# Second mixture of experts over a ranked list of experts, with registers read a position ahead

**Profile.** How to read it: one execution, slowest core, us unless ns; L and a number is a source line. 1 busy time by engine, 2 the same in 40 slices (tenths; PEclk the granted TensorE clock), 3 DMA queues, 4 the chain that set the end, 5 groups by cost and what they waited for, 6 DMA issues and landing times. The chain is left out here.

```text
span 909.2 us, 13301 instructions
## 1 busy us (share of the span) xinstructions
PE 758.6 (83%) x4016; PEld 556.3 (61%) x4039; DVE 481.9 (53%) x1302; ACT 275.6 (30%) x575; POOL 120.4 (13%) x123
## 2 busy tenths in 40 slices
PE   4767879998999899989999899777788468869990
PEld 3333336686678667865768799646445234668880
DVE  5888884245433543351162222368969985523345
ACT  1466544514351435123022122101036440112320
POOL 4000001010101010105024000260000000500004
PEclk9999999999999999999999999988889778989995
DMA  9900001000300030003126525330002000196612
GB/s 348 371 13 0 0 1 47 0 1 1 139 1 1 0 140 1 1 1 138 40 88 220 197 110 200 110 129 1 0 1 93 0 1 1 58 336 220 221 35 86
DMA packets 31155, 76.20 MB, mean 84 GB/s; under 512 B 2938, under 2 KB 21507, under 8 KB 27139
## 3 DMA queue, kind: packets, MB, share of 16 engines
q1 hardware_dynamic: 29186, 70.34, 21.5%
q0 software_dynamic: 1920, 5.25, 1.8%
HBM read 60.52 MB, written 15.06 MB: 83 GB/s over the span
## 5 line engine op out<-in xcount | busy, mean ns | idle before, releaser
L1393 PE MATMUL mps<-q_T,ff_w 128*128 128x128 f32 x800 | 99.4, 282 | 9.5 <-issue 9.4
L1393 PEld LDWEIGHTS mps<-q_T,ff_w 128*128 128x128 f32 x800 | 96.9, 197 | 15.4 <-issue 14.4
L1712 PE MATMUL gps<-ff_w,att_T 128*128 128x256 f32 x400 | 92.7, 381 | 0.1
L1393 PE MATMUL mps<-normed_T,ff_w 128*128 128x512 f32 (+1 forms) x288 | 82.9, 443 | 2.7 <-DVE normed_T L837 2.7
L1393 PE MATMUL mps<-ff_w,arena 128*128 128x256 f32 x360 | 79.0, 381 | 4.3 <-ACT arena L570 4.3
L1712 PEld LDWEIGHTS gps<-ff_w,att_T 128*128 128x128 f32 x400 | 73.4, 191 | 9.0 <-ACT att_T L737 0.5
L1393 PEld LDWEIGHTS mps<-ff_w,arena 128*128 128x128 f32 x360 | 68.2, 190 | 14.2 <-ACT arena L570 5.4
L1471 PE MATMUL gps<-graph 128*128 128x512 bf16 (+1 forms) x342 | 63.9, 318 | 14.6 <-DVE graph L907 9.4
L1171 DVE TENSOR_SCALAR att_T<-mps,moe_b 128x128 f32<-128x128 f32 x100 | 32.5, 348 | 74.3 <-PE mps L1393 74.3
L1393 PEld LDWEIGHTS mps<-normed_T,ff_w 128*128 128x128 f32 x288 | 44.8, 193 | 39.8 <-issue 36.2
L737 ACT ACTIVATE att_T<-mps,moe_b 128x128 f32<-128x128 f32 x100 | 33.3, 365 | 110.7 <-PE mps L1393 110.7
(11 more groups left out here) (343 smaller groups left out, 1194.9 us busy)
## 6 DMA issues: line engine op xcount, KB each, us to landing
ff_w<-in_moe_w SPq DMA_DIRECT2D x16, 1024.0 KB, 7.0
ff_w<-in_moe_w SPq DMA_DIRECT2D x32, 512.0 KB, 5.6
ff_w<-in_ff_w SPq DMA_DIRECT2D x8, 1024.0 KB, 11.9
expert_out<-arena SPq DMA_DIRECT2D x36, 128.0 KB, 1.7
mix_w<-in_mix_w SPq DMA_DIRECT2D x4, 1024.0 KB, 4.9
expert_in<-arena SPq DMA_DIRECT2D x1, 3456.0 KB, 25.8
expert_out<-arena SPq DMA_DIRECT2D x1, 3456.0 KB, 30.3
graph<-expert_in SPq DMA_DIRECT2D x1, 2432.0 KB, 10.8
```

The costliest lines, as they stand in the source:

```text
L1393: ins = pe.matmul(out[:, c:c + w], lhsT, rhs[:, c:c + w], start=(n == 0), stop=(n == len(pairs) - 1))
L1712: ins = pe.matmul(gps[:, 512:512 + D], hid_chunk[:, j, :], wd[:, j, :], start=(j == 0), stop=(j == J - 1))
```

**Old kernel.**

| what | value |
|---|---|
| time, median of 3 | 911.03 us (910.99 to 914.13) |
| the profiled execution, its span | 910.98 us, 909.2 us |
| TensorE, VectorE, ScalarE, GpSimd busy | 758.6, 481.9, 275.6, 120.4 us |
| 800 to 820 us: TensorE busy, granted clock, DMA share | 14.42 us of 20, 0.83, 0.96 |
| 820 to 840 us: the same | 19.93 us of 20, 1.00, 0.68 |
| 860 to 880 us: the same | 20.00 us of 20, 1.00, 0.10 |

**Computes.**

```python
gate_logits = x @ gate_w + gate_b                 # 625 x 16
topk_vals, topk_idx = jax.lax.top_k(gate_logits, 2)
topk_w = jax.nn.softmax(topk_vals, axis=-1)
h = jax.nn.relu(jnp.einsum('bsh,ehf->bsef', x, w1) + b1)
expert_out = jnp.einsum('bsef,efh->bseh', h, w2) + b2
sel = jnp.take_along_axis(expert_out, topk_idx[:, :, :, None], axis=2)
moe = jnp.sum(topk_w[..., None] * sel, axis=2)
y = x + moe
return (y - mean(y)) / sqrt(var(y) + 1e-5) * gamma + beta
```

**Patch.** In the second mixture an expert without tokens no longer gets a chunk, apart from the first four experts, which always run. VectorE ranks the others: `rank_i` holds, for each position, a number of chunks and an expert. The loop runs over positions: the first four, then four or eight (`quads` is 2 when more than 12 experts are on the list, else 1), then four; a position past the list runs one chunk with expert 0. All engines wait for the list (`order_ready`) before the second mixture's experts. In both mixtures each engine reads the registers of the next position inside the chunk loop, in every chunk. The rows are loaded in groups with other bounds (chunks up to 10 in the second group, before up to 5), and the last group is issued after the second expert's stores. ScalarE and VectorE address the bias by a register. ScalarE's and VectorE's loops are changed as TensorE's is; they read two registers a position.

```diff
-HEAD = NT + 1
+HEAD = 2 * NT + 1
...
+RING = 4
...
-            def load_expert(e):
+            def load_expert(u, e):
-                half = slice(e % 4 // 2 * KD * H1, (e % 4 // 2 + 1) * KD * H1)
-                sp.dma_start(ff_w1[:, e % 2, half], t["moe1_w1"][e]).then_inc(S["expert_loaded%d" % (e % 4)], 16)
+                half = slice(u // 2 * KD * H1, (u // 2 + 1) * KD * H1)
+                sp.dma_start(ff_w1[:, u % 2, half], t["moe1_w1"][bass.ds(e, 1)][0]).then_inc(S["expert_loaded%d" % u], 16)
...
+            def load_ranked(u, p):
+                load_expert(u, sp.value_load(rank_i[0:1, 1, bass.ds(p, 1)], min_val=0, max_val=E1 - 1))
...
-                for c0, c1, name in row_groups(m):
+                def load_rows(c0, c1, name):
                     sp.dma_start(x_all[m][:, c0 * D:c1 * D].rearrange("p (c d) -> p c d", d=D),
                                  xs[c0 * P:c1 * P].rearrange("(c p) d -> p c d", p=P)).then_inc(S[name], 16)
+                for group in row_groups(m)[:2]:
+                    load_rows(*group)
...
+                if m == 0:
+                    for e in range(E0):
+                        store_chunks(chunk_i[0:1, e:e + 1])
+                        if e + 2 < E0:
+                            load_ff(DEPTH + e + 2, t["moe0_w1"][e + 2], t["moe0_w2"][e + 2])
+                        elif e + 2 == E0:
+                            load_ff(DEPTH + E0, t["mix1_w1"], t["mix1_w2"])
+                        if e == 1:
+                            load_rows(*row_groups(m)[2])
+                else:
+                    sp.wait_ge(S["order_ready"], 1)
+                    for u in range(RING):
+                        store_chunks(chunk_i[0:1, u:u + 1])
+                        load_ranked(u, RING + u)
+                        if u == 1:
+                            load_rows(*row_groups(m)[2])
+                    quads = sp.value_load(quads_i[0:1, 0:1], min_val=1, max_val=E1 // RING - 2)
+                    with sp.Fori(0, quads) as q:
+                        for u in range(RING):
+                            store_chunks(rank_i[0:1, 0, bass.ds(q * RING + (RING + u), 1)])
+                            load_ranked(u, q * RING + (2 * RING + u))
+                    for u in range(RING):
+                        store_chunks(rank_i[0:1, 0, bass.ds(quads * RING + (RING + u), 1)])
...
+            link(pool.iota(chunk_from[:], pattern=[[0, E1], [P, NT]], base=0, channel_multiplier=0, allow_small_or_imprecise_dtypes=True))
+            link(pool.memset(chunk_from[:, 0:RING, 0:1], -1.0))
...
+                counted = exceeds[:, 0:experts, 1 - m:NT]
+                link(dve.tensor_tensor(counted, tokens_n[:, 0:experts, None].broadcast_to([P, experts, NT - 1 + m]),
+                                       chunk_from[:, 0:experts, 1 - m:NT], ALU.is_gt))
...
+                if m == 1:
+                    square = [P, E1, E1]
+                    rank, filled = a[:, 1, :], exceeds[:, :, 0]
+                    same = flat(x_mix[:])[:, 0:E1 * E1].rearrange("p (k e) -> p k e", e=E1)
+                    taken = flat(x_mix[:])[:, E1 * E1:3 * E1 * E1].rearrange("p (v k e) -> p v k e", k=E1, e=E1)
+                    dve.tensor_copy(rank_values[:, 0, :], chunk_n[:])
+                    dve.tensor_tensor(rank_values[:, 1, :], iota_f[:], filled, ALU.mult)
+                    dve.tensor_tensor(quads_f[:], rank[:, E1 - 1:E1], filled[:, E1 - 1:E1], ALU.add)
+                    link(dve.tensor_tensor(same, rank[:, None, :].broadcast_to(square), iota_f[:, :, None].broadcast_to(square), ALU.is_equal))
+                    for v in range(2):
+                        ins = dve.tensor_tensor(taken[:, v], same, rank_values[:, v, None, :].broadcast_to(square), ALU.mult)
+                    link(ins)
+                    dve.tensor_scalar(quads_i[:], quads_f[:], float(3 * RING), 1.0, ALU.is_gt, ALU.add)
+                    link(dve.tensor_reduce(rank_f[:], taken, AX.X, ALU.add))
+                    dve.tensor_scalar(rank_i[:, 0, :], rank_f[:, 0, :], 1.0, None, ALU.max)
+                    dve.tensor_copy(rank_i[:, 1, :], rank_f[:, 1, :]).then_inc(S["order_ready"], 1)
...
-                for e in range(experts):
-                    if m == 0:
-                        r, u = DEPTH + e, (DEPTH + e) % 2
-                        pe.wait_ge(S["ffw_loaded%d" % u], 32 * (r // 2 + 1))
-                    else:
-                        u = e % 4
-                        pe.wait_ge(S["expert_loaded%d" % u], 32 * (e // 4 + 1))
+                def run_expert(u, n, following=None):
                     wu, wd = expert_up(width, u), expert_down(width, u)
-                    n = pe.value_load(chunk_i[0:1, e:e + 1], min_val=1, max_val=NT)
                     with pe.Fori(0, n):
...
                         pe.reg_add(kept_no, kept_no, 1)
+                        if following:
+                            following()
...
+                def ranked(p):
+                    return lambda: pe.reg_mov(ahead, pe.value_load(rank_i[0:1, 0, bass.ds(p, 1)], min_val=1, max_val=NT))
...
+                    pe.wait_ge(S["order_ready"], 1)
+                    quads = pe.value_load(quads_i[0:1, 0:1], min_val=1, max_val=E1 // RING - 2)
+                    for u in range(RING):
+                        pe.wait_ge(S["expert_loaded%d" % u], 32)
+                        run_next(u, fixed(u + 1) if u + 1 < RING else ranked(RING))
+                    with pe.Fori(0, quads) as q:
+                        pe.reg_add(loads_no, loads_no, 32)
+                        for u in range(RING):
+                            pe.wait_ge(S["expert_loaded%d" % u], pe.snap(loads_no))
+                            run_next(u, ranked(q * RING + (RING + u + 1)))
```

More of the change, by code:

```diff
@@ L176, in build @@
         tokens_n = sb("tokens_n", [P, E1])
-        chunk_ends = sb("chunk_ends", [P, NT - 1])
-        exceeds = sb("exceeds", [P, E1, NT - 1])
+        chunk_from = sb("chunk_from", [P, E1, NT])
+        exceeds = sb("exceeds", [P, E1, NT])
+        rank_values = sb("rank_values", [P, 2, E1])
+        rank_f = sb("rank_f", [P, 2, E1])
+        rank_i = sb("rank_i", [P, 2, E1], I32)
+        quads_f = sb("quads_f", [P, 1])
+        quads_i = sb("quads_i", [P, 1], I32)
         chunk_n = sb("chunk_n", [P, E1])
-        scan_a = sb("scan_a", [P, E1])
-        scan_b = sb("scan_b", [P, E1])
+        scan_a = sb("scan_a", [P, 2, E1])
+        scan_b = sb("scan_b", [P, 2, E1])
         chunk_i = sb("chunk_i", [P, E1], I32)
@@ L312, in build @@
                  "x_beta_ready gathered0 gathered1 gathered2 gathered3 gathered4 stored pick_ready su_turned su_rows hs_turned "
-                 "hs_rows low_kept logit_ready mix1_base").split()
+                 "hs_rows low_kept logit_ready mix1_base order_ready").split()
         S = {n: sem("s_" + n) for n in names}
@@ L359, in _ @@
                 load_ff(DEPTH + e, t["moe0_w1"][e], t["moe0_w2"][e])
-            def load_expert(e):
-                half = slice(e % 4 // 2 * KD * H1, (e % 4 // 2 + 1) * KD * H1)
-                sp.dma_start(ff_w1[:, e % 2, half], t["moe1_w1"][e]).then_inc(S["expert_loaded%d" % (e % 4)], 16)
-                sp.dma_start(ff_w2[:, e % 2, half], t["moe1_w2"][e]).then_inc(S["expert_loaded%d" % (e % 4)], 16)
+            def load_expert(u, e):
+                half = slice(u // 2 * KD * H1, (u // 2 + 1) * KD * H1)
+                sp.dma_start(ff_w1[:, u % 2, half], t["moe1_w1"][bass.ds(e, 1)][0]).then_inc(S["expert_loaded%d" % u], 16)
+                sp.dma_start(ff_w2[:, u % 2, half], t["moe1_w2"][bass.ds(e, 1)][0]).then_inc(S["expert_loaded%d" % u], 16)
+            def load_ranked(u, p):
+                load_expert(u, sp.value_load(rank_i[0:1, 1, bass.ds(p, 1)], min_val=0, max_val=E1 - 1))
             no, written = (sp.alloc_register("sp_" + n) for n in ("chunk", "written"))
@@ L376, in moe, with store_chunks @@
                 sp.wait_ge(S["scattered"], 16 * 2 * NT * (m + 1))
-                for c0, c1, name in row_groups(m):
+                def load_rows(c0, c1, name):
                     sp.dma_start(x_all[m][:, c0 * D:c1 * D].rearrange("p (c d) -> p c d", d=D),
                                  xs[c0 * P:c1 * P].rearrange("(c p) d -> p c d", p=P)).then_inc(S[name], 16)
+                for group in row_groups(m)[:2]:
+                    load_rows(*group)
                 at = sp.alloc_register("sp_slot%d" % m)
                 sp.reg_mov(at, 0)
-                for e in range(experts):
-                    n = sp.value_load(chunk_i[0:1, e:e + 1], min_val=1, max_val=NT)
+                def store_chunks(count):
+                    n = sp.value_load(count, min_val=1, max_val=NT)
                     with sp.Fori(0, n):
@@ L402, in _ @@
             sp.wait_ge(S["gathered%d" % (NT - 1)], 32)
-            load_expert(1)
-            load_expert(3)
+            load_expert(1, 1)
+            load_expert(3, 3)
             sp.wait_ge(S["down_filled"], BANKS * (DEPTH + 1))
```

(128 more changed lines are left out.)

**Outcome.** The kernel now needs 2.5% less time.

| what | before | after |
|---|---|---|
| time, median of 4 | 911.01 us (909.22 to 914.13) | 888.64 us (886.45 to 891.81) |
| ratio, 95% interval | | 0.9754 (0.9722 to 0.9786) |
| the profiled execution, its span | 910.98 us, 909.2 us | 891.81 us, 888.9 us |
| first up product of the second mixture, from the span's start | 787.13 us | 787.74 us |
| from there to the product with the output biases ("the stage") | 95.34 us (to 882.47) | 74.39 us (to 862.13) |

The kernel became faster by 2.5%, 22.4 us by the medians. In the two traces the spans differ by 20.3 us, and 20.95 of it lies in one stage, the chunks of the second mixture. What stands ahead of the stage differs by 0.6 us and what follows it by 0.1 us. Ratios are taken over executions at the usual clock; two of the seven of one experiment, at 1,102 and 1,340 us with a granted clock of 0.69 and 0.57, are left out.

The account below looks back on a forecast made before the run. The prediction took TensorE to bound the kernel where the change acts. It summed 911.0 - 15.2 (four chunks) - 4.5 (later rows) + 1 (ranking) + 0.5 (first mixture) = 892.8 us, predicting 893 us, range 886 to 901.

Parts of the forecast that it names:

- That TensorE bounds the stage, and that exactly four chunks go: Second mixture: TensorE busy throughout; at least four of experts 4 to 15 empty, 12 positions instead of 16, exactly four chunks fewer.
- That a chunk is worth 3.81 us, 15.2 together: Second mixture in steady state: a chunk lasts 3.81 us, so dropping four saves 15.2 us.
- That the later rows give back 4.5 of the 7.4 us lost at the fifth chunk: Second mixture's fifth chunk: issuing the remaining rows later regains 4.5 of 7.4 us; ranked weights still share the queue.
- What the long wait costs in clock: Second mixture's fifth chunk: after waiting 5.58 us, its up product took 3.76 us instead of 1.95 at the low clock.
- That the ranking costs 1 us: Before the second mixture's experts: some twelve small VectorE operations precede TensorE's start; VectorE idle 3.88 us, so about 1 us shows.
- That the register reads are nil: Chunk loop: register reads leave a boundary and enter every chunk; taken as nil, with 2 us either way.
- That the first mixture loses 0.5 us: First mixture: stays as it is, perhaps 0.5 us worse.

**Why the prediction was right.**

The main cause of the measured gain is that four chunks of experts without tokens are no longer run. With them put back and all the rest of the change kept, the kernel took 912.42 us, ratio 1.0001 to the kernel before, against 0.9754 with them dropped. Their bare price is 14 to 16 us of the 22; dropping them also keeps a wait for weights from coming back. The stage, below, is the stretch from the second mixture's first up product to the product with the output biases, 95.34 us before and 74.39 after. The time forecast was 893 us, the measured one 888.64. Not every step held.

- **That TensorE bounds the stage, and that exactly four chunks go.** Held. TensorE was busy 20.00 of 20 us late in the second mixture before, and its up-product records in that mixture fell from 352 to 288, 16 a chunk: 22 chunks became 18. The forecast argued from the counts that at least four of experts 4 to 15 are empty; the count after bears it out.
- **That a chunk is worth 3.81 us, 15.2 together.** Held as the bare price. With the last rows loaded late enough that no chunk waits for weights, 22 chunks and 18 chunks lay 13.8 us apart in the stage and 16.2 us apart from the fourth chunk on. With the old order of the rows in both it was 14.1 and 16.4 us. In the order of the change they lay 19.3 us apart (93.64 against 74.39). The 4 to 5 us above the bare price are mainly a wait: with all 16 positions the seventh chunk stood 3.68 us for its weights and ran its up product in 3.65 us instead of 1.95.
- **That the later rows give back 4.5 of the 7.4 us lost at the fifth chunk.** This is the step that failed as the forecast put it, as a term of its own. The forecast kept 2.9 of the 7.4 us lost for a queue shared with the ranked weights, but looked at the fifth chunk alone and placed no wait behind it. Put alone into the kernel before, the new order shortened the stage by 1.6 us only (95.34 to 93.78): the fifth chunk stopped waiting and the seventh began, 3.66 us. Beside the dropped chunks the same order shortens the stage by 6.8 us (81.23 to 74.39), 5.1 of them from the fourth chunk on. The other 1.7 us lie in the first three chunks, where a down product ran at the low clock (3.40 us instead of 1.97); it did so in a run with the new order too, so they are not shown to be the order's. The two parts are not additive, and that the 4.5 us come near the 5.1 is luck. The queue must carry 4 MB of weights for positions five to eight and the last rows (1.8 MB) in some 20 us, and its engines were busy all the time (share 1.03 from 804 to 826 us with all 16 positions). Dropping an empty expert gives the queue a chunk's time more just there: in the kernel after the seventh chunk is a second chunk of the sixth position and needs no new weights, and the eighth waited 0.79 us.
- **What the long wait costs in clock.** The forecast took the slow up product (3.76 us instead of 1.95) as part of the 7.4 us. In the second mixture a long wait went with a slow up product in every trace: after 5.58 us of idling in the kernel before, after 3.68 and 3.48 us in two of the runs, it took 3.65 to 3.76 us; after 3.66 us in a third it took 2.92, and after 0.79 us 2.02. The Trainium skill, "TensorE: Matmul & The Clock Gate", section "HAM oscillation — how this bites in real kernels", says that waits for DMA between short spells of matmuls bring the gate back to half rate; the trace agrees: from 811 to 815 us in the kernel before the granted clock was 0.50, 1.2 instead of 2.4 GHz.
- **That the ranking costs 1 us.** The size was near, the cause wrong. The list was written at 786.5 us, and TensorE's first up product came at 787.74 right behind its own earlier matmuls. The first chunk did take 5.70 us instead of 4.55: ScalarE issued for 2.06 us instead of 1.35 before it copied the rows, and TensorE then waited 0.91 and 0.53 us for it. The program has ScalarE read more registers and wait for the list ahead of its loop; that this made it late is a reading of the program that no run tests.
- **That the register reads are nil.** Held against the kernel before: in steady state a chunk took 3.85 us on average there (820.76 to 878.57 us, 15 chunks), and 3.89 us over 18 chunks (804.64 to 874.63 us) in the ranked loop with all 16 positions and the last rows behind the fourth expert; with 12 positions and the same order it was 3.85 us (802.84 to 856.69 us, 14 chunks). But it is their place in the loop that makes them nil. Moved behind the loop the kernel took 896.61 us and the stage 79.55 us, 5.2 us more. VectorE then reads between one chunk's result and the next chunk's up product, and TensorE waited for it 3.2 us in all instead of 0.6; ahead of its own products, where its own read now stands, it idled 2.1 us instead of 0.2. The Trainium skill, "DMA: Bandwidth & Descriptors", section "Latency and other measured facts", gives about 600 ns as the floor of a `tensor_load`. The trace differs: its TENSOR_LOAD took 278 ns in the middle on ScalarE, 272 at the least, and the measurement decides.
- **That the first mixture loses 0.5 us.** Not seen. From its first up product to its last took 100.5 us before and 98.7 after. Some 1.5 of the 1.8 us are one up product at the low clock before (5.26 instead of 3.81 us, after 3.19 us of idling); with the changed code and all 16 positions it was there again (5.44 us), so this is no effect of the change. What moved is its start, 473.99 us before and 478.40 after; in the kernel before with only the new row loads it was 477.25, so at most a part of this belongs to the new code, and by the second mixture's first up product 0.6 us of it was left.

The range held because the bare price was right and the order of the rows gave its 4.5 us and a little more in this company, while the costs, some 0.6 us ahead of the stage and 0.6 in its first three chunks, stayed near the 1.5 us forecast. The median, 22.4 us faster, lies 1.5 us beyond the stage's 20.95 us; four executions of one kernel spread by 4.9 and 5.4 us, so nothing is made of that.

**What to carry to other kernels.**

Count passes, not work: where the program issues the same matmuls for an almost empty pass as for a full one, as here, leaving it out is worth its length on the bounding engine, plus whatever its transfers took from others. When a queue is full over a stretch, moving one transfer back moves the wait to the next one in line; look at the chunks behind the one that stood, and at what they load, before booking the whole wait as gain. Put the reads of the next step's registers (here 278 to 306 ns each) where the engine waits anyway, not between its last result and its next input.

**What the runs showed of the hardware that was not expected.**

A register read from on-chip memory took 278 ns (272 to 896) on ScalarE's sequencer (the part that steps through its program) and 306 ns (302 to 753) on VectorE's. With the reads of three engines put between positions instead of inside the chunk loop, the stage became 5.2 us longer over twelve positions, though VectorE, for which TensorE then waited 3.2 us in all, was busy only 7 of 22 us.

The length of a wait did not by itself decide whether the clock fell. At the one long wait of the first mixture the up product (3.81 us at full clock) took 5.44 us behind 2.20, 2.73 and 2.88 us of idling in three runs, and 5.26 us behind 3.19 us in the kernel before. It took 3.81 us behind 2.41, 2.44 and 2.47 us, and also behind 3.00 us in the kernel before with only the new row loads. In the second mixture two idle times of 1.79 and 0.53 us, 0.4 us of work apart, were followed by a down product of 3.40 us instead of 1.97, with a granted clock of 0.52. What decided is open.
